# The small heads of a six-stage decoder: fewer idle products, query parts formed from the bank, and another order of copies and output products

**Profiler page.** The page is one execution under the profiler, slowest core; times in us unless marked ns, Lnnn a source line. Parts: engine busy times, 40 slices in busy tenths (PEclk is TensorE's granted clock), DMA queues, the critical chain, the costliest instruction groups (busy, mean ns, idle before and its releaser), DMA issues.

```text
span 1844.4 us, 23998 instructions
## 1 busy us (share of the span) xinstructions
PE 1629.1 (88%) x9104; PEld 966.6 (52%) x9104; DVE 1359.1 (74%) x2211; ACT 808.5 (44%) x1363; POOL 848.2 (46%) x543
## 2 busy tenths in 40 slices
PE   3998888999997877899998878899999887779988
PEld 2446636455446645544545654645554574464455
DVE  4796686786886678688696679768779567967844
ACT  3442373444542365344443437344445244724421
POOL 2564362664663334266466224346645432516640
PEclk9999957999999999899999989889999998989999
DMA  9000220001000220001000220000100022000000
GB/s 352 1 1 1 84 66 14 1 35 47 1 1 11 92 45 4 19 1 69 12 1 1 80 46 23 19 1 1 69 12 1 1 81 58 12 6 1 1 1 6
DMA packets 30554, 58.90 MB, mean 32 GB/s; under 512 B 19234, under 2 KB 24106, under 8 KB 27881
## 3 DMA queue, kind: packets, MB, share of 16 engines
q1 hardware_dynamic: 29848, 56.61, 9.1%
q0 software_dynamic: 592, 0.77, 0.2%
HBM read 45.84 MB, written 11.53 MB: 31 GB/s over the span
## 4 chain that ended last, share of the span: by engine, by line
PE 66%; DVE 20%; ACT 5%; issue 3%; DMA 1%; POOL 1%; SPq 1%; DVEq 0%; ACTq 0%
PE ps L540 63%; ACT arena L1156 2%; DVE negm L1547 2%; DVE over_sum L1326 2%; DVE minus_max L1318 2%; DVE arena L1331 1%; PE ps L654 1%; PE ps L843 1%; DVE x L1452 1%; DVE arena L1496 1%; DVE arena L1420 1%; ACT arena L1070 1%; DMA arena_r<-k_scratch 1%; DVE arena L1486 1%; DVE negm L1417 1%
## 5 line engine op out<-in xcount | busy, mean ns | idle before, releaser
L457 POOL TENSOR_TENSOR arena<-arena 128x1024 f32<-128x1024 f32 x224 | 545.1, 2433 | 503.1 <-ACT arena L1070 485.6
L540 PE MATMUL ps<-arena_r 64*128 64x512 f32 (+3 forms) x2744 | 551.0, 434 | 33.3 <-DMA arena_r<-k_scratch 23.9
L1070 ACT ACTIVATE arena<-ps 128x1024 f32<-128x1024 f32 (+1 forms) x288 | 294.8, 1023 | 366.6 <-PE ps L540 366.6
L540 PEld LDWEIGHTS ps<-arena_r 64*128 64x128 f32 (+2 forms) x2744 | 260.5, 188 | 325.1 <-issue 137.7
L1318 DVE TENSOR_REDUCE minus_max<-ps 128x2 f32<-128x1024 f32 x224 | 269.6, 1203 | 120.1 <-PE ps L540 119.9
L540 PE MATMUL ps<-arena 128*64 128x512 f32 (+1 forms) x1152 | 298.3, 615 | 0.0
L1326 DVE RECIPROCAL over_sum<-ps 128x256 f32<-128x256 f32 x128 | 221.9, 1742 | 88.4 <-PE ps L540 88.0
L1156 ACT ACTIVATE arena<-ps,negm 128x512 f32<-128x512 f32 x256 | 174.2, 703 | 93.3 <-DVE negm L1547 93.2
L1547 DVE TENSOR_REDUCE negm<-ps 128x1 f32<-128x512 f32 x256 | 165.9, 679 | 45.4 <-PE ps L540 45.4
L510 POOL TENSOR_TENSOR arena<-arena,ident 128x512 f32<-128x512 f32 x64 | 81.5, 1273 | 200.5 <-ACT arena L1156 145.9
L540 PEld LDWEIGHTS ps<-arena 128*64 128x64 f32 (+1 forms) x1152 | 65.6, 136 | 119.9 <-issue 118.7
(11 more groups left out here) (239 smaller groups left out, 2325.2 us busy)
## 6 DMA issues: line engine op xcount, KB each, us to landing
att_w<-w_scratch SPq DMA_DIRECT2D x7, 3072.0 KB, 10.4
arena_r<-q_scratch SPq DMA_DIRECT2D x16, 256.0 KB
arena_r<-k_scratch SPq DMA_DIRECT2D x32, 128.0 KB
w_scratch<-arena SPq DMA_DIRECT2D x1, 3072.0 KB, 14.4
w_scratch<-att_w SPq DMA_DIRECT2D x1, 3072.0 KB, 21.6
att_wo<-woA_dram SPq DMA_DIRECT2D x4, 512.0 KB, 3.3
att_wo<-woE_dram SPq DMA_DIRECT2D x4, 512.0 KB, 11.8
q_scratch<-arena SPq DMA_DIRECT2D x8, 192.0 KB, 2.7
```

Source lines behind the costliest of these rows:

```text
L457: nc.gpsimd.tensor_tensor(acc[p % 2][0:r], first[0:r], pt[(nk * p + k) % SLOTS][0:r], ALU.add).then_inc(s["padd"], 1)
L540: return pe.matmul(out, lhsT, rhs, start=start, stop=stop, skip_group_check=True)
L1070: nc.scalar.activation(pt[i % SLOTS][0:n].rearrange("p (hh t) -> p hh t", hh=2), ps[0:n, 0:2, :], ACT.Exp).then_inc(s["prob"], 1)
```

**Old kernel.**

- median of three runs: 1846.21 us
- profiled execution, its own time: 1846.8 us
- span of that execution: 1844.4 us
- mean granted TensorE clock: 0.951 of full
- busy share: TensorE, VectorE, ScalarE, GpSimd: 88%, 74%, 44%, 46%
- first batch, 155 to 164 us (idle products, norm): TensorE busy, granted clock: 8.16 us, 0.81
- first batch, 165 to 169 us (query projection): the same: 3.26 us, 1.00
- first batch, 169 to 198 us (eight steps and projection): the same: 23.27 us, 1.00
- query parts: add and scale, round, subtract on VectorE: 0.75, 0.43, 0.69 us
- 128x512 copy out of PSUM on ScalarE: 0.59 us

**Reference program.**

```python
def _L0_xattn_ref(q, k, v, wq, bq, wk, bk, wv, bv, wo, bo):   # q = x [4,512,128]; k = v = ctx_1024 [4,77,128]
    B, S, D, H = (4, 256, 128, 16)
    DK = D // H                                                 # 8
    b, s, _ = q.shape
    def proj(x, w, bias):
        y = x @ w + bias
        return y.reshape(b, -1, H, DK).transpose(0, 2, 1, 3)
    qh, kh, vh = (proj(q, wq, bq), proj(k, wk, bk), proj(v, wv, bv))
    scores = jnp.einsum('bhqd,bhkd->bhqk', qh, kh) / np.sqrt(DK).astype(jnp.float32)
    attn = jax.nn.softmax(scores, axis=-1)
    out = jnp.einsum('bhqk,bhkd->bhqd', attn, vh)
    out = out.transpose(0, 2, 1, 3).reshape(b, s, D)
    return out @ wo + bo
...
x = _layernorm(x + _L0_attn_ref(x, ...), axis=-1)                    # stage A: 16 heads of 64
x = _layernorm(x + _L0_xattn_ref(x, ctx_1024, ctx_1024, ...), axis=-1)   # stage B: the small heads
x = _layernorm(x + _L0_ffn_ref(x, ...), axis=-1)                     # stage C: 8 GELU experts, 2 chosen
x = _layernorm(x + _L1_attn_ref(x, ...), axis=-1)                    # stage D: diagonal attention
x = _layernorm(x + _L1_xattn_ref(ctx_1024, x, ...), axis=-1)         # stage E: 16 heads of 64, tokens and context
x = _layernorm(x + _L1_ffn_ref(x, ...), axis=-1)                     # stage F: SwiGLU experts
```

**Modification.** All of it is in stage B. The idle products ahead of the transposes go from 22 to 14, those behind the query projection from 8 to 6. The factor 1/sqrt(8) moves from the queries to the keys (128x77). ScalarE writes the rounded query part directly from the bank with the bias, and VectorE forms the rest from the bank with one instruction; a float32 copy is no longer made. In ScalarE's stream the two copies of step n - 3 stand ahead of the exponential of step n. The multiplication by the inverse of the last step is made by VectorE instead of GpSimd. The output is copied in two pieces, 384 columns once six value products are done and the last 128 at the end, and three of the four projection products stand ahead of the value products of step 6 in TensorE's stream. The semaphore `aot` counts two for each batch, `norm` seven, and `q_hi` and `norm_last` are new; those lists are left out here.

```diff
--- before.py
+++ after.py
@@ -798,13 +798,6 @@
                 for g in range(2 * TT):
                     one_value(h, TT, g, (0, 1, 6, 7), split=False)
 
-            def project(b, s, ready, srcT, w, out):
-
-                pe.wait_ge(ready, past(ready) + 1)
-                for t in range(TT):
-                    ins = mm(out[:, tok[t]], srcT[:, tok[t]], w[:])
-                ins.then_inc(s["proj"], 1)
-
             def small_heads_kv(b):
                 if b:
                     pe.wait_ge(loaded, past(loaded))
@@ -818,7 +811,7 @@
                 s = B_
                 pe.wait_ge(xl_ok, past(xl_ok) + 1)
                 mm3(ps[:, 7, :], cols(split_w["wqB"], slice(0, P)), XT).then_inc(s["q_mm"], 1)
-                stay_warm(8)
+                stay_warm(6)
                 pe.wait_ge(s["kb"], past(s["kb"]) + 1)
                 pe.wait_ge(s["vm"], past(s["vm"]) + 1)
                 pe.wait_ge(s["q"], past(s["q"]) + 1)
@@ -835,7 +828,7 @@
                     if m == 0:
                         stay_warm(8, 6)
                     if 0 <= m < 2 * TT:
-                        pe.wait_ge(s["norm"], past(s["norm"]) + m + 1)
+                        pe.wait_ge(s["norm"] if m < 2 * TT - 1 else s["norm_last"], past(s["norm"] if m < 2 * TT - 1 else s["norm_last"]) + (m + 1 if m < 2 * TT - 1 else 1))
                         for g in range(2):
                             if m >= 1:
                                 pe.wait_ge(s["pt"], past(s["pt"]) + 2 * m + g - 1)
@@ -843,6 +836,10 @@
                                 ins = pe.transpose(ps[0:CTX, 4 + g, P * h:P * h + P], pb[m % 4][:, 4 * g + h, :], ident[:])
                             ins.then_inc(s["tr"], 1)
                     m = n - 4
+                    if m == 2 * TT - 2:
+                        pe.wait_ge(s["aot"], past(s["aot"]) + 1)
+                        for t in range(TT - 1):
+                            mm(YB[:, tok[t]], aoT[:, tok[t]], plain_w["woB"][:])
                     if m >= 0:
                         q, half = divmod(m, 2)
                         pe.wait_ge(s["pt"], past(s["pt"]) + 2 * m + 2)
@@ -851,7 +848,8 @@
                                 ins = mm(OB[TH * g:TH * g + TH, tok[q]], v_m[:, 4 * l + g, :], pbt[m % 2][:, 4 * (l - 2 * half) + g, :],
                                          start=l == 0, stop=l == 3)
                         ins.then_inc(s["pv"], 1)
-                project(b, s, s["aot"], aoT, plain_w["woB"], YB)
+                pe.wait_ge(s["aot"], past(s["aot"]) + 2)
+                mm(YB[:, tok[TT - 1]], aoT[:, tok[TT - 1]], plain_w["woB"][:]).then_inc(s["proj"], 1)
 
             def route(s, w):
                 for t in range(TT):
@@ -989,7 +987,7 @@
             for b in range(BATCH):
                 batch[0] = b
                 attention(b, "A", TT)
-                transpose_x(b, 1, x0, 22)
+                transpose_x(b, 1, x0, 14)
                 small_heads(b)
                 transpose_x(b, 2, x1, 18)
                 gelu_experts(b)
@@ -1113,19 +1111,23 @@
                 attention(b, "A", TT)
                 x_hi(b, 1)
                 s = B_
+                act.wait_ge(s["q_mm"], past(s["q_mm"]) + 1)
+                nc.scalar.activation(qb_h, YB, ACT.Identity, bias=bqB[:, 0:1]).then_inc(s["q_hi"], 1)
                 for n in range(2 * TT + 3):
-                    if n < 2 * TT:
-                        act.wait_ge(s["sub"], past(s["sub"]) + n + 1)
-                        nc.scalar.activation(pb[n % 4], pb[n % 4], ACT.Exp).then_inc(s["prob"], 1)
                     m = n - 3
                     if m >= 0:
                         if m >= 2:
                             act.wait_ge(s["pv"], past(s["pv"]) + m - 1)
+                        if m == 2 * TT - 1:
+                            nc.scalar.copy(aoT[:, 0:T - P], OB[:, 0:T - P]).then_inc(s["aot"], 1)
                         for g in range(2):
                             act.wait_ge(s["tr"], past(s["tr"]) + 2 * m + g + 1)
                             nc.scalar.copy(pbtf[m % 2][0:CTX, 4 * P * g:4 * P * g + 4 * P], ps[0:CTX, 4 + g, :]).then_inc(s["pt"], 1)
+                    if n < 2 * TT:
+                        act.wait_ge(s["sub"], past(s["sub"]) + n + 1)
+                        nc.scalar.activation(pb[n % 4], pb[n % 4], ACT.Exp).then_inc(s["prob"], 1)
                 act.wait_ge(s["pv"], past(s["pv"]) + 2 * TT)
-                nc.scalar.copy(aoT, OB).then_inc(s["aot"], 1)
+                nc.scalar.copy(aoT[:, T - P:T], OB[:, T - P:T]).then_inc(s["aot"], 1)
                 act.wait_ge(x32_ok, past(x32_ok) + 1)
                 x_hi(b, 2, key32[:, 0:T])
                 s = C_
@@ -1397,7 +1399,7 @@
 
                 s = B_
                 dve.wait_ge(s["kv"], past(s["kv"]) + 1)
-                link(v.tensor_scalar(k32, ps[:, 4, 0:CTX], bkB[:, 0:1], None, ALU.add))
+                link(v.tensor_scalar(k32, ps[:, 4, 0:CTX], bkB[:, 0:1], DB ** -0.5, ALU.add, ALU.mult))
                 link(v.tensor_copy(khB.bitcast(F32R), k32))
                 v.tensor_tensor(klB.bitcast(F32R), k32, khB, ALU.subtract).then_inc(s["ksplit"], 1)
                 v.tensor_tensor(v_b[:], ps[0:CTX, 5, 0:P], rows_w["bvB"][0:CTX], ALU.add).then_inc(s["v"], 1)
@@ -1405,9 +1407,9 @@
             def small_heads(b):
                 s = B_
                 dve.wait_ge(s["q_mm"], past(s["q_mm"]) + 1)
-                link(v.tensor_scalar(q32, YB, bqB[:, 0:1], DB ** -0.5, ALU.add, ALU.mult))
-                link(v.tensor_copy(qb_h, q32))
-                v.tensor_tensor(qb_l, q32, qb_h.bitcast(F32), ALU.subtract).then_inc(s["q"], 1)
+                dve.wait_ge(s["q_hi"], past(s["q_hi"]) + 1)
+                v.scalar_tensor_tensor(out=qb_l, in0=YB, scalar=bqB[:, 0:1], in1=qb_h.bitcast(F32), op0=ALU.add, op1=ALU.subtract
+                                       ).then_inc(s["q"], 1)
                 for n in range(2 * TT + 1):
                     if n < 2 * TT:
                         half = n % 2
@@ -1424,6 +1426,10 @@
                         dve.wait_ge(s["prob"], past(s["prob"]) + n)
                         link(v.tensor_reduce(sums[:, c], pb[(n - 1) % 4], AX, ALU.add))
                         v.reciprocal(rec[:, c], sums[:, c]).then_inc(s["rec"], 1)
+                last = 2 * TT - 1
+                dve.wait_ge(s["rec"], past(s["rec"]) + last + 1)
+                v.tensor_tensor(pb[last % 4], pb[last % 4], rec[:, 8 * last:8 * last + 8][:, :, None].to_broadcast([P, 8, CTX]),
+                                ALU.mult).then_inc(s["norm_last"], 1)
                 dve.wait_ge(s["proj"], past(s["proj"]) + 1)
 
             def pick(b, scores):
```

More of the change, by code:

```diff
@@ L50 @@
     "max_next_A": TT, "negmax_next_A": TT, "mt_next_A": 1, "mrow_next_A": 1,
-    "kv_B": 1, "ksplit_B": 1, "kb_B": 1, "v_B": 1, "vzero_B": 1, "vm_B": 1, "q_mm_B": 1, "q_B": 1, "score_B": 2 * TT, "sub_B": 2 * TT,
-    "prob_B": 2 * TT, "rec_B": 2 * TT, "norm_B": 2 * TT, "tr_B": 4 * TT, "pt_B": 4 * TT, "pv_B": 2 * TT, "aot_B": 1, "resid_B": 1, "proj_B": 1,
+    "kv_B": 1, "ksplit_B": 1, "kb_B": 1, "v_B": 1, "vzero_B": 1, "vm_B": 1, "q_mm_B": 1, "q_hi_B": 1, "q_B": 1, "norm_last_B": 1, "score_B": 2 * TT, "sub_B": 2 * TT,
+    "prob_B": 2 * TT, "rec_B": 2 * TT, "norm_B": 2 * TT - 1, "tr_B": 4 * TT, "pt_B": 4 * TT, "pv_B": 2 * TT, "aot_B": 2, "resid_B": 1, "proj_B": 1,
     "route_C": 1, "gin_C": 1, "gexp_C": 1, "up_C": EXP, "act_C": EXP, "down_C": EXP, "acc_C": EXP,
@@ L198, in build @@
         BEGUN = {"A": (4, TT, 1), "E": (0, 0, 0)}
-        B_ = sigs("B", "kv ksplit kb v vzero vm q_mm q score sub prob rec norm tr pt pv aot resid proj")
+        B_ = sigs("B", "kv ksplit kb v vzero vm q_mm q_hi q norm_last score sub prob rec norm tr pt pv aot resid proj")
         C_ = sigs("C", "route gin gexp up act down acc")
@@ L490, in _ @@
                                         ALU.add).then_inc(B_["resid"], 1)
-                for n in range(2 * TT):
+                for n in range(2 * TT - 1):
                     pool.wait_ge(B_["rec"], past(B_["rec"]) + n + 1)
```

**After the run.** Faster: a run takes 1.0% less time than it did.

The changed kernel took 1830.65 us (median of six executions, 1817.48 to 1837.45), against 1846.66 us (1844.91 to 1849.48, six executions) for the kernel before. The ratio is 0.9898, with a 95% interval of 0.9876 to 0.9919: 15 to 23 us less. Two things stand out. The gain of the medians, 16.0 us, is less than the 21 us that were forecast (the interval just includes them), and the executions of the changed kernel lie 20 us apart, those before 5 us.

What follows compares the result with a forecast made beforehand. Stage B was taken as one chain of hand-offs in each batch: 1.8, 0.6, 1.6 and 1.6 us saved make 5.6 us, 22 us for four, less 1 us for overlap, giving 1825 us, range 1818 to 1834 us.

Steps and rivals of the forecast that it cites:

- the 21 us that were forecast: Whole kernel: 22 us saved over four batches, less 1 us for imperfect overlap in PE's queue; 1825 us predicted.
- Eight idle products fewer let the transposes begin 1.8 us earlier: Start of stage B: TensorE comes free at about 161.6 us, transposes end with the tiles; about 1.8 us saved.
- ScalarE and one subtraction replace three VectorE operations: 0.6 us: Query parts before the scores: ScalarE's 0.59 and a 0.69 us subtraction replace 0.75 + 0.43 + 0.69 us; 0.6 us saved.
- Copies first keep VectorE from waiting for the scores: 1.6 us: Stage B's steps: with ScalarE's copies before the exponential, every step takes VectorE's 2.44 us; 1.6 us saved.
- TensorE's 2.50 us a step: Stage B's steps: TensorE's own work, about 2.5 us, was expected hardly to hold VectorE's 2.44 us step.
- The tail goes from 8.95 to 7.3 us: Last subtraction to residual: copies further ahead, last multiplication on VectorE, three output products out of the end; 1.6 us saved.
- The credit given to the last division: Stage B's tail: last multiplication on VectorE, as GpSimd's last two take 2.39 us; part of the 1.6 us saved.
- 5.6 us a batch, 22 us in all, less 1 us: Stage B's savings summed for each batch and for four, less 1 us for imperfect overlap in PE's queue.
- The strongest way to the other side: Ten idle products fewer lower TensorE's clock: steps some 4.7 us, about 1886 us; held unlikely, chance of slower 0.03.

**Why the prediction was right, and what its sum had too high.**

**The main cause of the gain is that stage B, the small heads, is shorter by 4.5 us in each batch at the full clock: 39.53 us before, 35.03 us after.** More than half of it, 2.4 us, is the order of ScalarE's copies and exponential: with the exponential put ahead again and all else kept, the stage took 37.41 us. Another 1.0 us are the idle products (36.02 us with them back), 0.4 us the query's rounded part and rest, formed from the bank with two operations instead of three, and about 0.7 us the output copied and projected in two pieces (what is left of the tail's 1.4 us when 0.7 us are taken off for the copies). Neither of these two was run alone; the 0.4 us are the shorter way from the query projection to the scores in the timeline. The last division on VectorE gave nothing: 35.03 us without it. A stretch of TensorE's lower clock in the stage makes the gain larger: 40.85 us before and 35.57 us after with 2.7 and 2.8 us of it, 5.3 us. Brought to equal time at the lower clock (0.36 us taken off for each microsecond of it, the slope over all executions), the whole kernel went from 1846.4 to 1827.0 us, 19.4 us; in the two profiled executions stage B lost 19.5 us.

Step by step, as the prediction had it, for one batch:

- *Eight idle products fewer let the transposes begin 1.8 us earlier.* So it was in the first batch, where a stretch at the lower clock falls on the idle products. In a batch without one, the 22 products took 5.29 us instead of 6.35, and leaving out eight gave 1.0 us, because the transposes then wait for the tiles (0.44 us before the first). This term was read from a batch at clock 0.81 and is too high for batches at the full clock. How much it was off over all is not settled: at equal time at the lower clock, the products alone were worth 7.2 us in the changed kernel and 6.1 us in the kernel before, 1.5 to 1.8 us a batch.
- *ScalarE and one subtraction replace three VectorE operations: 0.6 us.* It was 0.4 us. The copy with a bias took 0.69 us, not the 0.59 us of a plain copy, and the operation with three inputs 0.75 us, not 0.69.
- *Copies first keep VectorE from waiting for the scores: 1.6 us.* It was 1.7 us, with steps of 2.44 us, and the waits of 0.73 and 0.65 us went away. TensorE's 2.50 us a step did not hold it within eight steps: the scores of step 7 ended at 182.84 us, 0.6 us before VectorE took them. The order gave 0.7 us more at the tail, because the copies of the last steps no longer stand behind exponentials.
- *The tail goes from 8.95 to 7.3 us.* It went to 7.58 us. The credit given to the last division was wrong: with that division back on GpSimd, GpSimd ended 0.5 us ahead of the transposes that need it, since TensorE is in the step before, and that one waits for GpSimd's last multiplication but one; stage B stayed at 35.03 us. So this part of the mechanism was wrong, and did no harm to the sum only because the tail was forecast as a whole. VectorE's multiplication took 1.02 us, beginning while GpSimd was in its own. The Trainium skill (SBUF — State Buffer, Who interferes with whom) says that a VectorE instruction with two SBUF inputs contends with a GpSimd instruction that reads SBUF. The trace does not contradict that (the subtraction of the same size, which reads one input from PSUM, took 0.80 us), but no run here has this multiplication beside an idle GpSimd.
- *5.6 us a batch, 22 us in all, less 1 us.* The stage gives 4.5 us in a batch at the full clock; in the two profiled executions the four batches gave 5.3, 5.1, 3.7 and 5.5 us, depending on which of the two met the lower clock there. The 21 us are thus 1.6 us above the 19.4 us at equal clock. The median's 16.0 us is lower still by the chance of six executions, as is told below.
- *The strongest way to the other side was that fewer idle products let the clock fall.* Two kernels deny it. With the products back, the mean time at half clock stayed at 194 us; with the products alone taken from the kernel before, it went from 192 to 184 us. The three kernels with 22 idle products in that place have means of 192 to 198 us, the five with 14 of 175 to 195 us, so fewer products did not go with more low clock.

**Why six executions lie 20 us apart.** The unchanged stages D and E come in two forms with the same instructions. Windows of the kernel before, its second and third batch, stage D's tiles and then stage E (stretch, length, busy us and instructions of PE, PEld, DVE, ACT, POOL, granted clock, DMA share, GB/s):

```profile
649.70:735.80 86.10, 69.42 (x309) 43.17 (x308) 75.35 (x164) 54.86 (x143) 37.17 (x40) 0.97 0.08 19
735.80:899.50 163.70, 156.85 (x907) 88.36 (x906) 120.28 (x132) 70.25 (x92) 81.34 (x36) 0.97 0.07 25
1090.90:1179.80 88.90, 72.21 (x308) 44.63 (x308) 75.50 (x165) 55.02 (x143) 37.12 (x40) 0.94 0.07 19
1179.80:1347.50 167.70, 161.01 (x907) 90.48 (x905) 120.05 (x132) 70.16 (x92) 81.26 (x36) 0.94 0.07 25
```

The same of the changed kernel:

```profile
636.70:725.60 88.90, 72.18 (x308) 44.62 (x308) 75.56 (x164) 55.02 (x143) 37.09 (x40) 0.94 0.07 19
725.60:893.40 167.80, 161.13 (x907) 90.56 (x906) 120.14 (x132) 70.17 (x92) 81.34 (x36) 0.94 0.07 25
1080.70:1169.50 88.80, 72.09 (x309) 44.53 (x309) 75.62 (x165) 55.02 (x143) 37.12 (x40) 0.94 0.07 18
1169.50:1337.20 167.70, 161.05 (x907) 90.60 (x907) 120.09 (x133) 70.17 (x92) 81.30 (x36) 0.94 0.07 25
```

Both stages together take 249.8 us at a clock of 0.97, or 256.6 us at 0.94, with about 15 us against 31 us at the lower level. The kernel before has one of each here. The profiled execution of the changed kernel, its slowest, has two long ones; the changed kernel with the last division on GpSimd has two short ones (86.20 + 163.60 us in its second batch) and was 15.5 us shorter in its span. What goes with the form is where the low-clock stretch ahead of stage D falls. In the second and third batches of eight profiled kernels it began 3.6 to 4.1 us before the stage's first bias addition in eight cases, all of 256.3 to 256.7 us, and 2.5 to 2.9 us before it in six, all of 249.5 to 249.8 us; the two others (3.55 and 1.73 us) took 252.7 and 254.1 us. So half a microsecond to one of position goes with 7 us, but position is not all: at 3.55 us one batch took 252.7 us, at 3.56 us another 256.7 us.

In the changed kernel a batch of the long form lasted 443.8 us and brought the next stretch to the same place, 3.8 us before stage D in the second and the third batch, and 4.4 us in the fourth; with the last division on GpSimd a batch of the short form lasted 437.2 us, and the place was 2.7 and 2.5 us, but 4.0 us in the fourth batch. In the kernel before, the forms alternated. If an execution of the changed kernel kept its form, there would be executions of all long and all short batches, and so the 20 us; this is argued, since only one execution of each kernel was profiled. Moving stages C to F by 0.9 us in each batch, with four more idle products, brought the six executions to 10.6 us apart; 34 of the kernel before lie within 11.2 us. This agrees with the account, but it is one test with few executions, and what decides the form of an execution stays open.

On average the clock took little: the mean time at the lower clock was 194 us after and 192 before, less than 1 us of time. The median of the six, 16.0 us better than before, is one draw from a wide spread, and its interval of 15 to 23 us holds the 19.4 us.

**What to carry to other kernels.**

In a software pipeline over in-order engines, put the work that frees another engine (the copy out of PSUM) ahead of the work that only feeds the next step: here that was half of the gain. Before work at the end of a chain is moved to a faster engine, check which instance of it ends the wait; the last one was hidden behind the last but one. And judge a change of 0.5% by the length of the changed stage in batches at the full clock and in batches at the lower one, and at equal time at the lower clock, because the whole time carries swings of 7 us a batch in stages whose instructions did not change: one undone order cost 9.5 us in its stage and 1.4 us in the median.

**What the runs showed of the hardware.**

- The granted clock of an unchanged stage is set by more than its own instructions: stages D (tiles) and E had 15 or 31 us at the lower level with equal instructions. The Trainium skill (TensorE: Matmul & The Clock Gate, What's actually happening) says that the number of slow matmuls at a kernel's start varies between runs of one kernel, and puts the cost of that ramp below 1% of a typical kernel. Here the stretches at the lower clock lie throughout the kernel, and its executions differ by 1.1% (1817.48 to 1837.45 us).
- A microsecond at half clock cost 0.36 us of time on average over 88 executions of eight kernels, not half a microsecond. That would fit a chain which does not wait for TensorE all the time; this reason is argued, not shown.
- More idle products than are needed to bridge a wait bought no clock here. Each that outlasts the wait delays the chain by its own length, about 0.24 us at the full clock (5.29 us for 22 of them); stage B was 1.0 us shorter with ten fewer.
